# An eight-core attention and gated-FFN kernel: order of the first weight cast, the first exponential, its function table and the first loads

**Profiler page.** The page is one execution under the profiler, slowest core; times in us unless marked ns, Lnnn a source line. Parts: engine busy times, 40 slices in busy tenths (PEclk is TensorE's granted clock), DMA queues, the critical chain, the costliest instruction groups (busy, mean ns, idle before and its releaser), DMA issues.

```text
span 1728.7 us, 24158 instructions; the slowest of 8 cores (1709.8 to 1728.7 us)
## 1 busy us (share of the span) xinstructions
PE 1621.5 (94%) x7394; PEld 727.5 (42%) x7394; DVE 988.7 (57%) x1170; ACT 726.7 (42%) x822; POOL 329.3 (19%) x284
## 2 busy tenths in 40 slices
PE   5676699899999999999999999999999999999998
PEld 2222344344444444444444444444444444444443
DVE  3963768266873768456774556644764557612212
ACT  3562556224561365522662355412654245611412
POOL 0003254343442532233220311001100000000000
PEclk9878899899999999999999999999999999999999
DMA  8869689977997879979786868767646655354841
GB/s 262 237 188 290 210 242 265 290 210 254 252 291 245 268 236 262 262 238 284 225 217 235 247 205 252 217 181 197 193 162 187 170 153 183 122 154 127 283 132 49
DMA packets 173999, 374.95 MB, mean 217 GB/s; under 512 B 68403, under 2 KB 68404, under 8 KB 173876
## 3 DMA queue, kind: packets, MB, share of 16 engines
q1 hardware_dynamic: 165812, 351.40, 67.7%
q0 software_dynamic: 8064, 22.02, 5.0%
HBM read 320.93 MB, written 46.14 MB: 212 GB/s over the span
## 4 chain that ended last, share of the span: by engine, by line
PE 78%; DMA 8%; ACT 5%; SPq 3%; issue 3%; DVE 2%; POOL 1%; ACTq 0%; DVEq 0%; POOLq 0%
PE C_ps L723 16%; PE D_ps L723 15%; PE A_ps L691 10%; PE C_ps L832 7%; PE D_ps L832 7%; PE D_ps L808 5%; PE C_ps L808 5%; PE B_ps L691 5%; DMA pst<-wu 3%; ACT junk L955 1%; DMA xy<-x 1%; DMA wo_s<-ring 1%; PE B_ps L768 1%; DVE runs L1027 1%; ACT L992 1%
## 5 line engine op out<-in xcount | busy, mean ns | idle before, releaser
L723 PE MATMUL C_ps<-y1T,wg_buf 128*128 128x512 bf16 x1536 | 366.6, 382 | 9.6 <-ACT sgb L992 8.8
L723 PE MATMUL D_ps<-y1T,wu_buf 128*128 128x512 bf16 x1536 | 364.4, 380 | 2.1 <-POOL wu_buf L631 2.1
L1129 DVE TENSOR_TENSOR hbuf<-D_ps,sgb 128x512 bf16<-128x512 f32 x192 | 130.6, 683 | 202.7 <-PE D_ps L723 113.5
L992 ACT ACTIVATE sgb<-C_ps,cv_sb 128x512 bf16<-128x512 f32 x192 | 129.5, 688 | 251.1 <-PE C_ps L723 250.2
L723 PEld LDWEIGHTS C_ps<-y1T,wg_buf 128*128 128x128 bf16 x1536 | 150.2, 98 | 196.9 <-issue 21.0
L723 PEld LDWEIGHTS D_ps<-y1T,wu_buf 128*128 128x128 bf16 x1536 | 150.7, 98 | 185.0 <-issue 5.1
L955 ACT ACTIVATE junk<-work,stat 128x1024 bf16<-128x1024 f32 x60 | 69.0, 1150 | 360.8 <-DVE stat L1114 229.8
L691 PE MATMUL A_ps<-xT,wq_buf 128*128 128x512 bf16 x896 | 203.2, 380 | 0.0
L631 POOL CAST wu_buf<-pst 128x1024 bf16<-128x1024 int32 x96 | 132.0, 1393 | 334.7 <-PE D_ps L723 298.2
L832 PE MATMUL C_ps<-ring,hbuf 128*128 128x512 bf16 x624 | 185.6, 379 | 2.9 <-DMA ring<-wd_s 2.9
L832 PE MATMUL D_ps<-ring,hbuf 128*128 128x512 bf16 x624 | 185.6, 379 | 0.0
(11 more groups left out here) (136 smaller groups left out, 1534.2 us busy)
## 6 DMA issues: line engine op xcount, KB each, us to landing
pst<-wu SPq DMA_DIRECT2D x96, 512.0 KB, 8.5
pst<-wd SPq DMA_DIRECT2D x96, 512.0 KB, 5.7
wq_buf<-wq_s SPq DMA_DIRECT2D x84, 512.0 KB, 5.6
wg_buf<-wg_s SPq DMA_DIRECT2D x80, 512.0 KB, 5.1
ring<-wo_s SPq DMA_DIRECT2D x112, 256.0 KB, 3.2
wu_buf<-wu_s SPq DMA_DIRECT2D x48, 512.0 KB, 5.0
ring<-wd_s SPq DMA_DIRECT2D x72, 256.0 KB, 3.1
pst<-wg SPq DMA_DIRECT2D x32, 512.0 KB, 7.8
```

Source lines behind the costliest of these rows:

```text
L723: m = t.matmul(ps[:, U % 2 * 512:U % 2 * 512 + 512], wbuf[:, woff + ki * 128:woff + (ki + 1) * 128], y1T[:, ki * ST:(ki + 1) * ST], start= ...
L992: s.activation(sgb[U % 4][:], C_ps[:, U % 2 * 512:U % 2 * 512 + 512], AF.Silu, scale=cvap("inv127")).then_inc(a_sil, 1)
L1129: v.tensor_tensor(hbuf[:, a * ST:(a + 1) * ST], D_ps[:, U % 2 * 512:U % 2 * 512 + 512], sgb[U % 4][:], OP.mult).then_inc(v_h, 1)
```

**Old kernel.**

- median of 3 runs: 1726.09 us (1724.13 to 1730.56)
- profiled execution: 1730.25 us, span 1728.7 us on core 1
- spans of the cores: 1709.8 to 1728.7 us
- PE busy: 1621.5 us, 94%
- DVE busy: 988.7 us, 57%
- ACT busy: 726.7 us, 42%
- POOL busy: 329.3 us, 19%
- DMA moved: 374.95 MB, mean 217 GB/s

**Computes.**

```python
# x: [16, 2048, 1024]; w_qkv: [1024, 3072]; w_out: [2048, 1024]; 16 heads of 64
q, k, v = split(x @ w_qkv); q, k = phi(q), phi(k)          # phi(t) = elu(t) + 1
run_kv[t] = d * run_kv[t-1] + k[t]*v[t]                    # one scan per decay d
run_ks[t] = d * run_ks[t-1] + k[t]                         # d = sigmoid(alpha), sigmoid(beta)
den = clip(sum_over_head(q * run_ks), 1e-6)
attn = concat(q*run_kv/den for both decays) @ w_out
x = layernorm(x + attn)
h = silu(x @ (w_gate/127).T) * (x @ (w_up/127).T)          # w_gate, w_up, w_down: int32 in +-127
x = layernorm(x + h @ (w_down/127).T)
```

**Modification.** Three edits. ScalarE's list takes `ek0` ahead of `cq2`, the cast of the first v chunk. A one-row Exp of `ab_sb` into `ebuf` is added to ScalarE's preamble, and `ek0` waits for its semaphore. SyncE issues the two halves of the first k weight chunk ahead of the four x loads, not behind them.

```diff
--- before.py
+++ after.py
@@ -52,7 +52,7 @@
          "g0 g1 den1.0 g2 den1.1 g3 k2 g4 g5 v2 g6 g7 q2 g8 g9 g10 den2.0 "
          "k3 g11 den2.1 g12 v3 g13 g14 q3 g15 g16 g17 den3.0 g18 den3.1 "
          "g19 g20 g21 g22 g23")
-ACT_PRO = ("cq0 cq1 cq2 ek0 cq3 eq0 cq4 rc0.0 rc0.1 ek1 cq5 cq6 eq1 cq7 "
+ACT_PRO = ("cq0 cq1 ek0 cq2 cq3 eq0 cq4 rc0.0 rc0.1 ek1 cq5 cq6 eq1 cq7 "
            "rc1.0 rc1.1 ek2 cq8 cq9 eq2 ex0 ex1 cq10 rc2.0 rc2.1 ek3 cq11 eq3 "
            "ex2 ex3 cwp0 "
            "cwp1 rc3.0 rc3.1 cwp2 cwp3 cwp4 cwp5")
@@ -562,11 +562,11 @@
             s.dma_start(out=out_d[SEQ - 1, r0:r0 + 128, :],
                         in_=work[:, c * DM:(c + 1) * DM]).then_inc(s_fin, 16)
 
+        stage_a(0)
         for c in range(NCH):
             s.dma_start(out=work[:, c * DM:(c + 1) * DM],
                         in_=x_in[0, c * 128:c * 128 + 128, :]).then_inc(
                             s_x0[c], 16)
-        stage_a(0)
         stage_a(1)
         stage_a(2)
         for i in range(9):
@@ -890,6 +890,7 @@
         s.wait_ge(a_dec, 1)
         s.activation(dtmp_sb[:], dtmp_sb[:], AF.Relu,
                      bias=cvap("neg_eps8", 1)).then_inc(a_dec, 1)
+        s.activation(ebuf[0:1, 0:2 * NH], ab_sb[:], AF.Exp).then_inc(a_dec, 1)
 
         def cast(i, dst):
             s.wait_ge(s_ast[i % 3], 32 * (i // 3 + 1))
@@ -923,6 +924,8 @@
                 s.wait_ge(p_k, idx + 1)
                 if idx:
                     s.wait_ge(v_q, idx)
+                else:
+                    s.wait_ge(a_dec, 3)
                 s.activation(ebuf[:], A_ps[:], AF.Exp)
                 if idx:
                     s.wait_ge(v_kv, idx)
```

**Estimate beforehand.** The prediction took TensorE to fill 94% of the span, the change acting only in its first 31 us. 1.15 + 1.28 - 0.7 gave some 1.7 us, of which 1 to 1.5 would reach the end: 1724.7 us, within 1719 to 1730.

**After the run.** New time over old: 0.9983, so close to no change.

The changed kernel took 1723.77 us (median), the kernel before in the same comparison 1727.89 us: ratio 0.9983, 95% interval 0.9976 to 0.9990, so 0.17% faster, within the stated 0.5% on either side. The profiled execution took 1724.41 us; its slowest core is core 0 with a span of 1722.8 us, the others lie between 1708.9 and 1720.3. In some executions the cores of one die run slower at a lower granted clock; medians include these executions, and ratios leave them out.

What follows compares the result with a forecast made beforehand.

Steps and rivals of the forecast that it cites:

- Gain on ScalarE: Before the first q projection: 1.15 us of waiting behind the v chunk's cast and a 1.28 us table load are removed.
- Cost of the load order: At the first k projection: x lands last with 2.65 us of work behind it, against 1.91, so start 0.7 us later.
- a lead of 1.7 us at the first q projection: Sum at the first q projection: 1.15 + 1.28 - 0.7, exponential and relu done at about 28.6 instead of 30.25.
- Loss on the way: At the next x load, 21.03 us long with DMA engines fully busy: part is swallowed, 1 to 1.5 us remain.
- The other side: At the start: x lands later, k projection near 21 us, busy DMA swallows the rest, time about 1727.

**Why the prediction was right, and which terms were off.**

The main cause: before, the first q projection waited on ScalarE until the v chunk had landed, been cast, and an Exp table had been loaded: the first exponential started 3.4 us after the k projection whose accumulator it reads had ended (28.8 and 25.4 us in the mean of the cores). On core 1 of the kernel before, where the k projection ended at 25.87, the v cast and the exponential stood here (timeline: start us, us, engine, line, operation, [idle before <-releaser]), with the table load between them:

```profile
25.09 1.91 ACT L896 ACTIVATE wq_buf<-hbuf 128x2048 bf16<-128x2048 f32 x1 [1.98 <-DMA hbuf<-wq]
...
28.31 1.02 ACT L926 ACTIVATE ebuf<-A_ps 128x1024 f32<-128x1024 f32 x1
```

TensorE stood idle for 5.6 us in the mean of the cores. With the two ScalarE edits alone (the exponential ahead of the v cast, the table loaded in the preamble) it stood for 2.4 us, the first q projection started at 27.6 us instead of 31.0, and the mean span of the cores fell by 2.5 ± 0.9 us; the time of the slowest core shows it less clearly, at a ratio of 0.9991 (0.9979 to 1.0002). Moving the exponential alone took 1.7 ± 1.2 us from the mean span, loading the table early alone 0.9 ± 0.5. The load order is not seen to give any of the gain: alone it measured 1.0013 (1.0000 to 1.0025), and with it the ScalarE edits came to 0.9992 instead of 0.9991.

- Outcome. The forecast was 1724.7 us in a range of 1719 to 1730, a gain of 1.4 us. Measured was 1723.77, with a ratio of 0.9983 (0.9976 to 0.9990), 2.9 us of 1727.89. A second measurement gave 0.9992 (0.9982 to 1.0002), 1.4 us. The two intervals share 0.9982 to 0.9990, 1.7 to 3.1 us; the forecast gain lies just under that. That it came so near is in part luck: the gain on ScalarE was put about 1 us too low and the cost of the load order 1.2 us too low, so that a lead of 1.7 us at the first q projection was forecast and 1.4 was measured, and the loss that was then taken off did not show.
- Gain on ScalarE. The prediction took 1.15 us for the wait behind the v cast and 1.28 us for the table load, 2.43 together, from one core. The runs showed 3.4 us at the start of the q projection with both edits, in the mean of the cores. The table was worth 1.40 us in front of the exponential, with the load at 1.28. The rest is the wait for the v chunk and its cast: from the end of the k projection to the end of that cast it was 2.1 us in the mean of the cores, 1.1 on the core that was read.
- Cost of the load order. The prediction had the k projection start 0.7 us later, since x and the first chunk together would land when they did before and the x path behind the last landing is 0.7 us longer. Measured were 1.9 us later in the mean of the cores (21.6 instead of 19.6), and 1.4 with the load order alone. Two halves: the last piece of x was taken up at 18.6 us in the mean, 1.0 after the first weight chunk had been taken up before (17.6), and from there to the k projection it was 3.0 us instead of 2.1. The second half is the path's own 0.7 us, of which the prediction knew, and a longer hand-over to TensorE behind it. Why the last piece of x lands later than the weights did when they were last was not tried.
- A term that was missing. The prediction priced every matmul by the row it had. In five of eight cores the first q projection took 3.61 us instead of the 5 to 6.5 us of the kernel before: on core 5 the granted clock was 1.00 (2.4 GHz) where it had been 0.64, part of it at 1.2 GHz. So the v projection behind it came 3.0 us earlier, the q projection only 1.4. It goes with the idle time ahead: none of eight cores at full clock in the kernels with 4.4 us or more of mean idle time, three in the one with 3.6, four or five in those with 2.4. With the load order alone, transposes right ahead of the k projection but 4.4 us of idle time behind it, none had it. The Trainium skill, TensorE: Matmul & The Clock Gate, Part 1, says that "the default state is throttled, and activity releases the throttle"; the traces agree, 1.00 after 2.35 us of idle time and 0.64 after 5.37 on the same core. The idle time alone does not settle it: core 1 of the changed kernel, 2.35 us idle too, took 5.30 us. In the three executions with 2.4 us of mean idle time (the whole change twice, the two ScalarE edits alone) the split follows the k projection ahead: the 14 cores that had run its 16 matmuls in 4.76 to 5.68 us ran the q projection in 3.61, and the ten that had taken 5.81 to 6.57 took 5.16 to 5.30, with the granted clock falling from 1.00 to 0.50 within half a microsecond of the q projection's start. What sets the length of the k projection was not tried.
- Loss on the way. The prediction let part of the gain be swallowed where the load of the next x, some 20 us long, meets busy DMA engines. The traces do not show it: from the start of the first q projection to the start of the next x's transposes it was 50.4 to 51.7 us in the mean of the cores in every kernel that was profiled, though that q projection started anywhere from 27.6 to 37.5. With the ScalarE edits alone the q projection came 3.4 us earlier and the transposes 3.3 (79.3 instead of 82.7); with eight exponentials added ahead of the first, they came 6.5 and 6.0 us later, and the kernel took 7.2 us more (4.6 to 10). Whether a gain of one or two microseconds loses something after that is open: for 3.4 us of lead the mean span fell by 2.5 ± 0.9.
- The other side. The prediction feared that x would land later, with the k projection near 21 us, and the time at 1727. The first came true, at 21.6, the second not: the q projection still came earlier, since its wait for the v cast and the table load was gone.

Not settled: whether the load order takes anything from the other two edits in the time. It costs 1.4 to 1.9 us at the first k projection, but the whole change and the ScalarE edits alone, at mean spans of -1.9 ± 0.9 and -2.5 ± 0.9 us, differ by less than they scatter. A small gain from the load order in company with the other two is not ruled out either.

**What to carry to other kernels.**

An in-order engine that both fills buffers and frees accumulators should free the accumulator first when the data it would wait for is needed later: here the v chunk was wanted by the v projection alone, and waiting for it held TensorE. Shortening a wait ahead of matmuls can return more than the wait where the clock then stays up, as on five of eight cores here: the q projection came 1.4 us earlier and the v projection behind it 3.0. So count the idle time before a burst, not only the burst. When two loads are both needed for a start, the one with the longer path behind its landing belongs first; swapping them made the start 1.4 to 1.9 us later, more than the 0.9 us by which the paths differ.

**What the runs showed of the hardware.**

The same 16 matmuls took 3.61 us on five cores and 5.25 to 5.30 on three of one execution, after 2.3 to 2.6 us of idle time; after the 3.6 to 7.2 us of the kernel before none took less than 4.98. Which of the two it was went with the k projection just ahead, on all 24 cores of the three executions with some 2.4 us of idle time: 3.61 us behind one of 4.76 to 5.68 us, and over 5 us behind one of 5.81 to 6.57. A switch of ScalarE's table was worth 1.40 us, barely more than its 1.28 us load, and two copies between two exponentials needed no load. A delay of 6.5 us put in at 27 us came out at the end of a kernel of 1.7 ms: 7.2 us, interval 4.6 to 10.
